# The first two head groups scored from unsplit q and k moved within SBUF, first weight splits at later steps, the rotation behind the merge, second banks for block 0

## The chip, the cores and the metric

The kernel runs on one core of one Trainium2 chip. The metric is the device time of one execution in microseconds (us), as the median of several runs. TensorE (PE) multiplies matrices, VectorE (DVE), ScalarE (ACT) and GpSimd (POOL) work elementwise, SyncE (SP) mainly issues DMAs; PE, DVE, ACT, POOL and SP each run their own queue of instructions in order and wait for one another through semaphores.

## The reference

Eight sequences of 512 tokens with 256 features go through attention with a local window (16 heads of 16 features, rotary position), a residual with a layer norm, and a gated feed-forward network with two hidden layers, another residual and another layer norm:

```python
qkv = x @ Wqkv
q, k, v = jnp.split(qkv, 3, axis=-1)          # each to (8, 16 heads, 512, 16)
q, k = _apply_rope(q, k)                      # q*cos + rotate_half(q)*sin
allowed = (dist <= 0) & (dist >= -(w - 1))    # w = 128
scores = jnp.einsum('bhqd,bhkd->bhqk', q, k) / jnp.sqrt(jnp.float32(d))
weights = jax.nn.softmax(jnp.where(allowed, scores, -jnp.inf), axis=-1)
x = _layernorm(x + out @ Wout)                # out = weights @ v
h = silu(x @ w1.T * s1) * (x @ w2.T * s2)     # 1024 wide, ternary weights
h = gelu(h @ h1.T * sh1)
h = gelu(h @ h2.T * sh2)
x = _layernorm(x + h @ w3.T * s3)
```

All of it is float32.

## The kernel before

**Precision.** A float32 operand of a large product is split into a high part (fp32r, made by ACT) and a low part (the rest, a subtract on DVE or POOL), and the product is three matmuls: high by high, low by high, high by low. For the scores the parts are stacked along the contraction: of one head, q stands as (high, high, low) and k as (high, low, high), three times 16 rows, so that one matmul with 48 rows (`PARTS`) gives all three products.

**Steps.** A block b is one sequence of 512 tokens. The first part of the kernel is a loop over steps T, 16 for each block. In a step four heads' scores of one tile of 128 queries are made (`scores(T)`, L762: two heads at partition 0 and two at partition 64, `r` = 0 and 1; 128 queries by 256 keys each). Four steps make one head group `hg` of four heads, four head groups a block. The steps T = 0 to 23 hold the attention of block 0 (16 steps) and the beginning of that of block 1; from T = 24 (`FFN_AT`) on, the feed-forward network of block b lies in steps 24+16b to 39+16b, three pieces (`UNITS`, L852) a step beside the attention of the blocks that follow. The second part (the second hidden layer, L985 and L919) follows behind the loop.

**A step's chain.** ACT copies the scores of the two `r` to `merged_s` (L1028), DVE takes the masked keys from there (`merge(T)`, COPY_PREDICATED L1275; where there is no earlier tile, an add of the bias, L1270), reduces the row minimum `low` (L1279), ACT makes the exponentials (L1038), DVE the inverse sum (L1299), POOL multiplies (`prob`, L1631), PE transposes (L776), DVE masks the transposed tile (`masks`, L1289 and L1291), PE weighs v (L789). `scores(T+1)` waits for `merge(T)`.

**q and k.** PE makes q and k of a block in two halves `hf` (`project_qk`, L687), each half as A and B, the first and the second half of a head's features. DVE multiplies (`rope_first` for A, L1254 and L1255; `rope_second` for B, L1259 and L1260), POOL adds and subtracts (L1577, L1578), ACT makes the high part (`qk_top`, L1021), POOL the low part (`qk_bottom`, L1588). SP stores the parts to DRAM (`store_high`, `store_low`, L435 and L444) and loads a head group in the stacked order into one of three buffers (`load_qk`, L455). In block 0 half 0 is rotated by DVE alone (`first_rotate`, L1400 and L1401), its low part is made by DVE (L1409), and its head group 0 goes straight to its buffer by 24 small DMAs, 12 on SP's queue and 12 on ACT's (`first_group_high`, `first_group_low`, L396 to L407).

**The shared bank.** The products A and B of q and k, V (v), P (the output projection) and N (the transposes of x ahead of the feed-forward network, L746) use one bank, `ps_misc`, in the order of `MISC`. `misc_free` makes each wait until the use before it has been read; after an A that is the second product of `rope_first` (`rope_read`).

**The weights.** The feed-forward weights come in 12 slots through a ring of three buffers. For block 0 a slot is loaded raw, ACT makes the high part (`weight_top`, L1084), POOL the low part (`weight_bottom`, L1604) in step `RAW_STEP[j] + 1`, and both are stored for the later blocks.

**Order.** Every engine's order is written out by hand in its own loop over T; constants such as `RAW_STEP`, `QK_A` and `TURN_STEP` name the step in which something is done. In DVE's step the order is: inverse, rotation (`rope_first`, `rope_second`), residual, `bx_low` (low part of N), merge, masks, and the rest.

Of the kernel before, what the change touches and what calls it, by code (L numbers as in the profile page):

```python
# [7 lines left out]
ALU = mybir.AluOpType  # L8
# [6 lines left out]
P = 128  # L15
NB = 8
# [33 lines left out]


# [22 lines left out]
RAW_STEP = (3, 6, 9) + tuple(FFN_AT + (4 * j - 6) // 3 for j in range(NRING, SLOTS))  # L74
# [122 lines left out]
def build(nc, x, xT, wqkv, wout, wffn, wh2, w3, s1, s2, sh1, sh2, s3, cos, sin, lower, upper, bias, ident, out):  # L197
    x_v = x.rearrange("(b t p) d -> b p t d", b=NB, t=NT)
    out_v = out.rearrange("(b t p) d -> b p t d", b=NB, t=NT)
    with ExitStack() as ctx:  # L200
# [88 lines left out]
        half1_hi, half1_lo = sb("half1_hi", [P, 2, TB], F32R), sb("half1_lo", [P, 2, TB], F32R)  # L289
        assert cursor[0] <= zone_h0_end  # L290
# [45 lines left out]
        N_CONST = 11  # L336

        const_in, const_set, zero_set = sem("const_in"), sem("const_set"), sem("zero_set")
        wattn_in = [sem("wq0_in"), sem("wq1_in"), sem("wo_in")]
# [7 lines left out]
        v_ready = sem("v_ready")  # L347
# [38 lines left out]
        def qk_count(g):  # L386

            return 64 * (g // NQK + 1) + (20 * 16 if g % NQK == 0 else 0)

        def first_group_high(eng, r):  # L390

            for j in range(2):
                at = HALF * (r + 2 * j)
                lo = SLOT * r
                q, k = qk_hi[at:at + HALF].bitcast(F32), qk_hi[64 + at:64 + at + HALF].bitcast(F32)
                eng.dma_start(qk_s[0][lo:lo + 16, 0, j].bitcast(F32), q).then_inc(qk_in[0], 16)  # L396
                eng.dma_start(qk_s[0][lo + 16:lo + 32, 0, j].bitcast(F32), q).then_inc(qk_in[0], 16)
                eng.dma_start(qk_s[0][lo:lo + 16, 1, j].bitcast(F32), k).then_inc(qk_in[0], 16)
                eng.dma_start(qk_s[0][lo + 32:lo + 48, 1, j].bitcast(F32), k).then_inc(qk_in[0], 16)

        def first_group_low(eng, r):

            for j in range(2):
                at = HALF * (r + 2 * j)
                lo = SLOT * r
                eng.dma_start(qk_s[0][lo + 32:lo + 48, 0, j].bitcast(F32), qk_lo[at:at + HALF].bitcast(F32)).then_inc(qk_in[0], 16)
                eng.dma_start(qk_s[0][lo + 16:lo + 32, 1, j].bitcast(F32),  # L407
                              qk_lo[64 + at:64 + at + HALF].bitcast(F32)).then_inc(qk_in[0], 16)
# [4 lines left out]
        def _(sp):  # L413

            sp.dma_start(wq_f[:, 0], wqkv[:, 0]).then_inc(wattn_in[0], 16)
            sp.dma_start(xT_raw[:], xT[0]).then_inc(xT_in, 16)
# [165 lines left out]
            for T in range(STEP_END):  # L582
# [1214 lines left out]
```

## Time and profile before

| | us |
|---|---|
| median of 3 runs | 1310.13 (1311.02, 1310.13, 1305.74) |
| the profiled execution, its own time | 1305.13 |
| its span | 1303.3 |
| busy in the span: PE, DVE, ACT, POOL | 1247.2, 801.5, 646.5, 535.3 |

The profile is of one execution. Its times begin with its span, so that an instruction at 27.02 starts 27.02 us into it. "Idle before" is the time in which an engine had nothing to run ahead of an instruction, with the releaser that ended it; the granted clock of PE is 1.00 at 2.4 GHz and 0.50 at 1.2 GHz.

### The profile page before, as it was taken

The numbers are of one execution on the slowest core, as the hardware profiler recorded it, in microseconds if no ns is written. First come the engines' busy times: TensorE is split into PE (matmuls) and PEld (weight loads), VectorE is DVE, ScalarE is ACT, GpSimd is POOL, SyncE is SP. The second block draws the span as 40 slices with busy tenths as digits, with TensorE's granted clock in tenths as the row PEclk, the third lists the DMA queues.
The fourth block names the chain that finished last, engine by engine and source line by source line (L and its number), as shares of the span: only waits on it lengthen the run. The fifth ranks groups of instructions, "written<-read, shape, count | busy, mean of one in ns | idle before, by whom it ended". The sixth has DMA issues, their size and how long they took to land.

```text
span 1303.3 us, 21529 instructions
## 1 busy us (share of the span) xinstructions
PE 1247.2 (96%) x7140; PEld 988.3 (76%) x7140; DVE 801.5 (61%) x1498; ACT 646.5 (50%) x1857; POOL 535.3 (41%) x549
## 2 busy tenths in 40 slices
PE   5678999999999999999999999999999999999997
PEld 3445768777777777777777777788888888888886
DVE  5778745764765774775684672417767557557554
ACT  3665654643554564455364462247484373364332
POOL 2553765442452353353254571228734204204201
PEclk8768999999999999999999999999999999999999
DMA  5874599588578579579669977788895674674521
GB/s 142 249 204 97 158 304 314 186 254 272 192 209 296 192 205 307 173 208 300 214 183 311 316 281 250 282 290 309 280 407 169 207 275 157 205 272 159 178 97 49
DMA packets 111134, 298.32 MB, mean 229 GB/s; under 512 B 13552, under 2 KB 22384, under 8 KB 110896
## 3 DMA queue, kind: packets, MB, share of 16 engines
q1 hardware_dynamic: 110736, 296.55, 69.4%
q8 instruction: 58, 0.95, 0.3%
q10 hardware_dynamic: 288, 0.39, 0.1%
q14 instruction: 52, 0.43, 0.1%
HBM read 206.72 MB, written 81.00 MB: 221 GB/s over the span
## 4 chain that ended last, share of the span: by engine, by line
PE 88%; DMA 3%; POOL 3%; SPq 2%; ACT 2%; DVE 1%; issue 1%; ACTq 0%; DVEq 0%; POOLq 0%
PE bank L852 39%; PE bank L985 23%; PE bank L919 7%; PE bank L776 5%; PE bank L789 4%; PE bank L762 4%; PE bank L687 3%; PE bank L707 2%; PE bank L696 1%; POOL ring_lo L1604 1%; DMA ring_raw<-in_wffn 1%; DMA qk_d<-qk_lo 1%; PE bank L746 1%; DMA xT_raw<-in_xT 1%; ACT prob L1038 1%
## 5 line engine op out<-in xcount | busy, mean ns | idle before, releaser
L985 PE MATMUL bank<-op_hi,wc 128*128 128x512 f32 x880 | 281.4, 390 | 0.0
L1631 POOL TENSOR_TENSOR prob<-prob,inv 128x512 f32<-128x512 f32 x128 | 133.0, 1041 | 193.6 <-DVE inv L1299 193.6
L852 PE MATMUL bank<-h_hi,ring_hi 128*128 128x512 f32 x512 | 207.1, 405 | 3.3 <-POOL ring_lo L1604 2.9
L852 PE MATMUL bank<-h_hi,ring_lo 128*128 128x512 f32 x512 | 201.2, 393 | 0.0
L852 PE MATMUL bank<-h_lo,ring_hi 128*128 128x512 f32 x512 | 199.9, 390 | 0.0
L1038 ACT ACTIVATE prob<-merged_s,low 128x128 f32<-128x128 f32 x512 | 198.4, 398 | 0.2 <-DVE low L1279 0.2
L985 PEld LDWEIGHTS bank<-op_hi,wc 128*128 128x128 f32 x880 | 165.5, 188 | 33.4
L1028 ACT ACTIVATE merged_s<-bank 128x256 f32<-128x256 f32 x192 | 63.1, 381 | 253.5 <-PE bank L762 253.3
L985 PE MATMUL bank<-op_lo,wc 128*128 128x512 f32 x440 | 171.9, 391 | 0.0
L1275 DVE COPY_PREDICATED merged_s<-take_s,bank 128x256 f32<-128x256 uint8 x192 | 74.0, 439 | 89.8 <-ACT merged_s L1028 88.5
L1371 DVE TENSOR_TENSOR op_lo<-r,op_hi 128x512 fp32r<-128x512 f32 x112 | 96.7, 868 | 50.1 <-ACT op_hi L1117 49.9
L852 PEld LDWEIGHTS bank<-h_hi,ring_hi 128*128 128x128 f32 x512 | 96.7, 189 | 22.0 <-POOL ring_lo L1604 3.6
L852 PEld LDWEIGHTS bank<-h_hi,ring_lo 128*128 128x128 f32 x512 | 96.4, 188 | 21.5
L1598 POOL TENSOR_TENSOR h_lo<-h_s,h_hi 128x512 fp32r<-128x512 f32 x64 | 82.2, 1296 | 73.7 <-ACT h_hi L1069 73.7
L852 PEld LDWEIGHTS bank<-h_lo,ring_hi 128*128 128x128 f32 x512 | 96.9, 189 | 18.3
L1117 ACT ACTIVATE op_hi<-r 128x512 fp32r<-128x512 f32 x112 | 67.5, 619 | 80.9 <-PE bank L985 78.0
L852 PE MATMUL bank<-bx_hi,ring_hi 128*128 128x512 f32 x256 | 104.3, 408 | 1.4 <-POOL ring_lo L1604 1.4
L776 PE MATMUL bank<-ident_s,prob 128*128 128x128 f32 x512 | 88.3, 298 | 14.9 <-POOL prob L1631 8.3
L1289 DVE COPY_PREDICATED probT<-lower_s,bank 128x512 f32<-128x512 uint8 x128 | 93.7, 732 | 12.7 <-PE bank L776 12.6
L1038 ACT ACTIVATION_READ_ACCUMULATOR prob<-merged_s,low 128x1 f32 x512 | 100.9, 197 | 0.0
L852 PE MATMUL bank<-bx_hi,ring_lo 128*128 128x512 f32 x256 | 100.4, 392 | 0.0
L852 PE MATMUL bank<-bx_lo,ring_hi 128*128 128x512 f32 x256 | 99.8, 390 | 0.0
(135 smaller groups left out, 2487.1 us busy)
## 6 DMA issues: line engine op xcount, KB each, us to landing
ring_hi<-w_hi_d SPq DMA_DIRECT2D x84, 512.0 KB, 5.3
ring_lo<-w_lo_d SPq DMA_DIRECT2D x84, 512.0 KB, 6.5
wc<-wc_d SPq DMA_DIRECT2D x84, 512.0 KB, 3.6
qk_s<-qk_d SPq DMA_DIRECT2D x124, 192.0 KB, 4.9
h_d<-h_s SPq DMA_DIRECT2D x64, 256.0 KB, 5.7
r<-h_d SPq DMA_DIRECT2D x64, 256.0 KB, 5.7
qk_d<-qk_hi SPq DMA_DIRECT2D x28, 512.0 KB, 6.6
wc_d<-wc SPq DMA_DIRECT2D x28, 512.0 KB, 5.3
```

What stands on the lines that cost most here:

```text
L776: mm = pe.transpose(ps_probT[:, c * P:(c + 1) * P], prob[T % NPROB][:, c, :], ident_s[:, :])
L852: mm = pe.matmul(acc[:, :], w, a, start=(first and n == 0), stop=(last and n == 2))
L919: mm = pe.matmul(ps_y[b % 2][t // 2][:, (t % 2) * D:(t % 2 + 1) * D], a, w, start=(u % KH == 0 and t % 2 == 0 and n == 0), stop=(u % KH == ...
L985: mm = pe.matmul(ps_tile[m][:, :], wt, a, start=(o in OPENS and kk == 0 and n == 0), stop=(kk == QK - 1 and n == 2), skip_group_check=True)
L1028: act.activation(merged_s[T % 2][:, r::2, :], ps_score[r][:, :].rearrange("p (h n) -> p h n", h=2)[:, :, P:2 * P], ACT.Copy).then_inc(copi ...
L1038: a = act.activation(prob[T % NPROB][:, c, :], merged_s[T % 2][:, c, :], ACT.Exp, bias=low[T % 2][:, c:c + 1], scale=-1.0, accum_out=total ...
L1117: act.activation(op_hi[O % NOP][:, kk, :], source[o][:, kk, :], ACT.Copy).then_inc(op_high, 1)
L1275: dve.copy_predicated(dst, take_s[:].unsqueeze(1).broadcast_to([P, 2, P]), src).then_inc(merged, 1)
L1289: op = dve.copy_predicated(probT[i][:, :, 0:P], lower_s[:].unsqueeze(1).broadcast_to([P, GH, P]), turned)
L1371: dve.tensor_tensor(op_lo[O % NOP][:, kk, :], source[o][:, kk, :], op_hi[O % NOP][:, kk, :].bitcast(F32), ALU.subtract).then_inc(op_split, 1)
L1598: pool.tensor_tensor(h0_lo[:, m, :], h0_s[m % 2][:], h0_hi[:, m, :].bitcast(F32), ALU.subtract).then_inc(h0_split, 1)
L1631: pool.tensor_tensor(p[:], p[:], inv[T % 2][:].unsqueeze(2).broadcast_to([P, GH, P]), ALU.mult).then_inc(prob_ready, 1)
```

## The change

1. Head groups 0 and 1 of block 0 (`WHOLE` = 2) are scored from the unsplit float32 q and k: 16 rows instead of 48, both operands float32. Half 0 of block 0 is rotated into a new buffer `half0`, and `move_whole` moves it into the group buffers by DMAs within SBUF: group 0 by four on SP's queue and four on ACT's, group 1 by eight on SP's. Its high and low part, their stores and the load of group 1 from DRAM are gone; the counts of the semaphores follow (`halves_made`, `rotated`).
2. In the first rotation DVE does four products and the sum, POOL the difference beside it (`sine_ready`). Some constants are set after both rotations. x and the second weight of block 0 are loaded and split in pieces.
3. The raw weights of slots 0 to 2 are split in steps 8, 13 and 18 instead of 4, 7 and 10. Their low part stays on POOL; that of the slots from 3 on goes from POOL to the end of DVE's step.
4. SP stores the high and the low part of a half of block b > 0 in one step, ahead of the weights and head moves of that step; before, the low part came one step later and behind them.
5. In DVE's step the rotation stands behind `merge(T)`, and `residual` and `bx_low` ahead of it, for all blocks.
6. The second P and the second N of block 0 use two banks of the feed-forward network instead of `ps_misc`, and the parts of the second N are made one step earlier.

```diff
+WHOLE = 2
+MOVES = 8
-RAW_STEP = (3, 6, 9) + tuple(FFN_AT + (4 * j - 6) // 3 for j in range(NRING, SLOTS))
+RAW_STEP = (7, 12, 17) + tuple(FFN_AT + (4 * j - 6) // 3 for j in range(NRING, SLOTS))
...
+        def move_whole(eng, g, r):
             for j in range(2):
+                at, lo = HALF * (GH * g + r + 2 * j), SLOT * r
+                for qk in range(2):
+                    eng.dma_start(qk_s[g][lo:lo + HD, qk, j].bitcast(F32),
+                                  half0[64 * qk + at:64 * qk + at + HALF]).then_inc(qk_in[g], 16)
+
+        def misc_bank(kind, b, n):
+            if b == 0 and n == 1 and kind in "PN":
+                return ps_ffn[0 if kind == "P" else 1]
+            return ps_misc
...
@@ SP
-            sp.wait_ge(qk_high, 1)
-            first_group_high(sp, 0)
-            sp.wait_ge(qk_low, 1)
-            first_group_low(sp, 0)
+            sp.wait_ge(rope_sum, 2)
+            move_whole(sp, 0, 0)
             sp.wait_ge(first_done, 6)
             sp.dma_start(xT_raw[:], xT[1]).then_inc(xT_in, 16)
-            store_high(0, 0)
-            store_low(0, 0)
-            load_qk(0, 1)
+            for r in range(2):
+                move_whole(sp, 1, r)
             store_high(0, 1)
             store_low(0, 1)
...
             for T in range(STEP_END):
+                for hf in range(2):
+                    b = att_block(T, QK_B[hf] + 3)
+                    if b is not None and b > 0:
+                        store_high(b, hf)
+                        store_low(b, hf)
...
-                for hf in range(2):
-                    b = att_block(T, QK_B[hf] + 3)
-                    if b is not None and b > 0:
-                        store_high(b, hf)
-                    b = att_block(T, QK_B[hf] + 4)
-                    if b is not None and b > 0:
-                        store_low(b, hf)
@@ PE, scores(T)
-                        mm = pe.matmul(ps_score[r][:, j * 2 * P:(j + 1) * 2 * P],
-                                       src[lo:lo + PARTS, 0, j, i * P:(i + 1) * P],
-                                       src[lo:lo + PARTS, 1, j, k0:k0 + 2 * P], start=True, stop=True)
+                        rows = slice(lo, lo + (HD if g < WHOLE else PARTS))
+                        q, k = src[rows, 0, j, i * P:(i + 1) * P], src[rows, 1, j, k0:k0 + 2 * P]
+                        if g < WHOLE:
+                            q, k = q.bitcast(F32), k.bitcast(F32)
+                        mm = pe.matmul(ps_score[r][:, j * 2 * P:(j + 1) * 2 * P], q, k, start=True, stop=True)
@@ DVE, the loop over T
+                a = att_block(T, PROJ_STEP[1] + 1)
+                if a is not None:
+                    residual(a, 1)
+                a = att_block(T, TURN_STEP[1] + 1)
+                if a is not None and a > 0:
+                    bx_low(a, 1)
...
+                if T < STEPS * NB:
+                    merge(T)
                 for hf in range(2):
                     a = att_block(T, QK_A[hf] + 1)
                     if a is not None and a > 0:
...
                         rope_second(ps_misc)
-                a = att_block(T, PROJ_STEP[1] + 1)
-                if a is not None:
-                    residual(a, 1)
...
-                if T < STEPS * NB:
-                    merge(T)
...
+                for j in range(NRING, SLOTS):
+                    if T == RAW_STEP[j] + 1:
+                        weight_bottom(j)
@@ POOL, the loop over T
-                for j in range(SLOTS):
+                for j in range(NRING):
                     if T == RAW_STEP[j] + 1:
                         weight_bottom(j)
```

In the order of SP's queue the opening of before has, behind the first three DMAs of group 0 (`qk_s_94` is the buffer of group 0, `qk_s_95` that of group 1):

```order
L399 DMA qk_s_94<-qk_hi 16x1x512
L406 DMA qk_s_94<-qk_lo 16x1x512 [waits qk_low]
L407 DMA qk_s_94<-qk_lo 16x1x512
L406 DMA qk_s_94<-qk_lo 16x1x512
L407 DMA qk_s_94<-qk_lo 16x1x512
L573 DMA xT_raw<-in_xT 128x1024 [waits first_done]
L435 DMA qk_d<-qk_hi 32x2x1024 [waits qk_high]
L435 DMA qk_d<-qk_hi 32x2x1024
L444 DMA qk_d<-qk_lo 32x1024 [waits qk_low]
L444 DMA qk_d<-qk_lo 32x1024
L455 DMA qk_s_95<-qk_d 48x2x512 [waits qk_out]
```

The same place of the changed kernel, SP's queue (`half_133` is `half0`):

```order
L408 DMA qk_s_94<-half_133 16x1x512 x3
L579 DMA xT_raw<-in_xT 128x1024 [waits first_done]
L408 DMA qk_s_95<-half_133 16x1x512 x8
L443 DMA qk_d<-half_hi 64x2x1024 [waits qk_high]
L443 DMA qk_d<-half_hi 64x2x1024
```

The low parts, the stores of half 0 and the load of group 1 through DRAM have left the queue.

On DVE the step T = 55 of before reads (`merged_s_100`, `low_109` and `inv_113` are its buffers; the steps 39, 71, 87 and 103 have the same rows):

```order
L1299 RECIPROCAL inv_113<-total_111 128x4 [waits prob_ready,exp_done]
L1254 TENSOR_TENSOR rope_p<-bank,cos_s 128x512 [waits qk_low,misc_done]
L1255 TENSOR_TENSOR rope_q<-bank,sin_s 128x512
L1275 COPY_PREDICATED merged_s_100<-take_s,bank 128x2x128 [waits copied] x2
L1279 TENSOR_REDUCE low_109<-merged_s_100 128x4 [waits exp_done,merged]
L1289 COPY_PREDICATED probT_104<-lower_s,bank 128x4x128 [waits probT_done,head_done]
L1340 TENSOR_TENSOR bx_lo<-bank,bx_hi 128x512 [waits bx_hi_ready]
```

and of the changed kernel:

```order
L1309 RECIPROCAL inv_113<-total_111 128x4 [waits prob_ready,exp_done]
L1285 COPY_PREDICATED merged_s_100<-take_s,bank 128x2x128 [waits copied] x2
L1289 TENSOR_REDUCE low_109<-merged_s_100 128x4 [waits exp_done,merged]
L1264 TENSOR_TENSOR rope_p<-bank,cos_s 128x512 [waits qk_low,misc_done]
L1265 TENSOR_TENSOR rope_q<-bank,sin_s 128x512
L1299 COPY_PREDICATED probT_104<-lower_s,bank 128x4x128 [waits probT_done,head_done]
L1350 TENSOR_TENSOR bx_lo<-bank,bx_hi 128x512 [waits bx_hi_ready]
```

The two products of the rotation moved from ahead of the merge and its minimum to behind them. PE's order in the same step is the same in both kernels; of before (the last row is N, and `rope_read` counts the products of the rotation):

```order
L762 MATMUL bank<-qk_s_95 128x256 [waits merged] x2
L762 MATMUL bank<-qk_s_95 128x256 x2
L789 MATMUL bank<-probT_106,v_s_98 32x256 [waits mask_done]
L789 MATMUL bank<-probT_106,v_s_98 32x256 x3
L789 MATMUL bank<-probT_107,v_s_98 32x128 x4
L776 MATMUL bank<-ident_s,prob_102 128x128 [waits mask_done,prob_ready]
L776 MATMUL bank<-ident_s,prob_102 128x128 x3
L746 MATMUL bank<-ident_s,x_s 128x128 [waits x1_ready,rope_read]
```

Nothing moved here; what N waits for stands later in DVE's queue.

## Rows read from the trace of the kernel before

**Rows 1.** Stretches: us, PE busy (instructions), granted clock, DMA share, GB/s

```profile
27.02:39.06 12.04, 7.74 (x34) 0.50 0.82 251
...
126.12:236.28 110.16, 105.73 (x627) 0.98 0.77 248
236.28:338.69 102.41, 102.29 (x625) 1.00 0.73 232
```

**Rows 2.** Waits of PE before 215 us: total, times, longest

```profile
PE bank L852 <- POOL ring_lo L1604: 4.3, 3, 2.4
...
PE bank L746 <- DVE bx_lo L1340: 1.5, 1, 1.5
...
PE bank L707 <- DVE x_s L1314: 0.8, 1, 0.8
```

**Rows 3.** Timeline of the opening: start, us, engine, line, [idle before <- releaser]

```profile
13.91 0.68 DVE L1401 TENSOR_TENSOR rope_p<-rope_p,rope_q 128x512 f32<-128x512 f32 x1
...
15.71 1.29 ACTq L396 DMA_DIRECT2D qk_s<-qk_hi  x1
...
24.21 0.72 ACTq L407 DMA_DIRECT2D qk_s<-qk_lo  x1
...
27.02 0.79 PE L762 MATMUL bank<-qk_s 48*128 48x256 f32 x4 [10.00 <-DMA qk_s<-qk_lo]
```

**Rows 4.** Timeline of PE: float32 warm-up (L859), fp32r products, 512 columns each

```profile
5.93 2.74 PE L859 MATMUL bank<-probT 128*128 128x512 f32 x6
...
8.73 0.39 PE L687 MATMUL bank<-xT_lo,wq_hi 128*128 128x512 f32 x1
8.96 0.40 PE L687 MATMUL bank<-xT_hi,wq_lo 128*128 128x512 f32 x1
```

**Rows 5.** Timeline of PE: scores T = 4, weighing of v, scores T = 6 and 16

```profile
39.06 0.50 PE L762 MATMUL bank<-qk_s 48*128 48x256 f32 x4
...
43.02 0.64 PE L789 MATMUL bank<-probT,v_s 128*32 128x256 f32 x8
...
46.85 1.13 PE L762 MATMUL bank<-qk_s 48*128 48x256 f32 x4 [3.19 <-DVE merged_s L1275]
...
90.01 0.80 PE L762 MATMUL bank<-qk_s 48*128 48x256 f32 x4 [4.77 <-DMA qk_s<-qk_d]
```

**Rows 6.** Timeline of block 0's feed-forward network in step T = 31

```profile
178.61 2.36 POOL L1604 TENSOR_TENSOR ring_lo<-ring_raw,ring_hi 128x1024 fp32r<-128x1024 f32 x1 [2.94 <-ACT ring_hi L1084]
...
181.02 0.50 PE L852 MATMUL bank<-h_hi,ring_hi 128*128 128x512 f32 x1 [2.35 <-POOL ring_lo L1604]
```

**Rows 7.** Timeline of DVE: a subtract of 128x1024

```profile
15.72 1.23 DVE L1409 TENSOR_TENSOR qk_lo<-rope_p,qk_hi 128x1024 fp32r<-128x1024 f32 x1 [0.72 <-ACT qk_hi L1021]
```

**Rows 8.** Timeline of step T = 55

```profile
330.88 0.69 DVE L1254 TENSOR_TENSOR rope_p<-bank,cos_s 128x512 f32<-128x512 f32 x1 [1.25 <-PE bank L687]
...
331.31 0.66 ACT L1028 ACTIVATE merged_s<-bank 128x256 f32<-128x256 f32 x2 [4.41 <-PE bank L762]
331.49 0.68 DVE L1255 TENSOR_TENSOR rope_q<-bank,sin_s 128x512 f32<-128x512 f32 x1
...
332.09 0.76 DVE L1275 COPY_PREDICATED merged_s<-take_s,bank 128x256 f32<-128x256 uint8 x2
...
332.49 0.60 PE L746 MATMUL bank<-ident_s,x_s 128*128 128x128 f32 x4
...
332.89 0.69 DVE L1279 TENSOR_REDUCE low<-merged_s 128x4 f32<-128x512 f32 x1
```

**Rows 9.** Timeline, T = 2: a copy and the merge that waits for it

```profile
29.42 0.66 ACT L1028 ACTIVATE merged_s<-bank 128x256 f32<-128x256 f32 x2 [2.36 <-PE bank L762]
29.91 0.77 DVE L1275 COPY_PREDICATED merged_s<-take_s,bank 128x256 f32<-128x256 uint8 x2 [0.51 <-ACT merged_s L1028]
```

**Rows 10.** Stretches around two stops of PE, columns as in Rows 1

```profile
150.97:158.00 7.03, 5.66 (x33) 1.00 0.95 240
182.30:185.70 3.40, 3.40 (x9) 0.50 1.08 360
```

More of the change, by code:

```diff
@@ L432, in store_high @@
                         sp.wait_ge(qk_in[g % NQK], qk_count(g))
-                lo = 32 if n == 0 else 0
-                for rows, parts in ((slice(lo, 64), slice(0, 2)), (slice(64 + lo, 128), slice(0, 3, 2))):
+                for rows, parts in ((slice(0, 64), slice(0, 2)), (slice(64, 128), slice(0, 3, 2))):
                     sp.dma_start(rows_d[hf][rows, parts],
-                                 src[rows].bitcast(F32).unsqueeze(1).broadcast_to([64 - lo, 2, 2, TB])
+                                 src[rows].bitcast(F32).unsqueeze(1).broadcast_to([64, 2, 2, TB])
                                  ).then_inc(qk_out, 16)
             def store_low(b, hf):
-                sp.wait_ge(qk_low, 2 * b + hf + 1)
-                src, lo = half1_lo if b == 0 and hf == 1 else qk_lo, 32 if b == 0 and hf == 0 else 0
-                for rows, part in ((slice(lo, 64), 2), (slice(64 + lo, 128), 1)):
+                sp.wait_ge(qk_low, halves_made(b, hf))
+                src = half1_lo if b == 0 else qk_lo
+                for rows, part in ((slice(0, 64), 2), (slice(64, 128), 1)):
                     sp.dma_start(rows_d[hf][rows, part], src[rows].bitcast(F32)).then_inc(qk_out, 16)
@@ L698, in project_v, with project_out @@
                 return mm
-            def project_out(pair):
+            def project_out(acc, pair):
                 for u in range(2):
@@ L717, in misc_free @@
                 kind, b, n = MISC[no - 1]
+                if b == 0 and n == 1 and kind in "PN":
+                    n = 0
                 if kind in "AB":
@@ L1066, in h0_top @@
                 if b == 0:
-                    act.wait_ge(qk_out, 2 * QK_STORES)
+                    act.wait_ge(qk_out, QK_STORES)
+                    for g in range(WHOLE):
+                        act.wait_ge(qk_in[g], qk_count(g))
                 wait_count(act, ffn_done, UNITS * b)
@@ L1203, in _ @@
                     bx_top(a, 0)
+                    if a == 0:
+                        bx_top(a, 1)
                 for hg in range(NG):
@@ L1403, in _ @@
-            first_rotate(0)
+            for kc in range(KD):
+                dve.wait_ge(x0_hi, kc + 1)
+                dve.tensor_tensor(xT_lo[:, kc], xT_raw[:, kc], xT_hi[:, kc].bitcast(F32),
+                                  ALU.subtract).then_inc(x0_split, 1)
+            for part, cols in enumerate((slice(0, 2 * D), slice(2 * D, 3 * D))):
+                dve.wait_ge(wattn_hi, part + 2)
+                dve.tensor_tensor(wq_lo[:, 1, cols], wq_f[:, 1, cols], wq_hi[:, 1, cols].bitcast(F32),
+                                  ALU.subtract).then_inc(wattn_split, 1)
@@ L1421, in _ @@
                         gating(b, m)
+                a = att_block(T, PROJ_STEP[1] + 1)
+                if a is not None:
+                    residual(a, 1)
+                a = att_block(T, TURN_STEP[1] + 1)
+                if a is not None and a > 0:
+                    bx_low(a, 1)
+                if b is not None:
+                    for m in SILU_EARLY.get(f, ()):
+                        swish(b, m)
+                if T < STEPS * NB:
+                    merge(T)
                 for hf in range(2):
```

163 lines of the change are left out of this document (77 added, 86 removed).

## The prediction, made before the changed kernel was run

> **What bounds the kernel now.** I read the stretches first, since the share of busy time over the whole span hides that the kernel has two regimes. From the second block on PE is never out of work: 102.29 of 102.41 us in a block [rows 1], so that there every stop of PE lengthens the kernel by its whole length. Before that PE is starved. T0 to T3 (the scores' steps 0 to 3) take 12.04 us with 7.74 busy at half the clock, and the feed-forward network of block 0 takes 110.16 where a later block takes 102.41 [rows 1]. The list of PE's waits before 215 us and the timelines then name what PE stood for: 10.00 for the DMAs of the first group, 3.19 at T6 and 4.77 at T16, and smaller ones for the shared bank and the weights' low parts [rows 2, 3, 5, 6]. The change goes at these. What is left to read is where it touches the full regime: the rotation behind the merge, in every block.
>
> **The first scores: 7.4 us earlier.** Before, the rotation ended at 14.59 (13.91 and 0.68), the first of 12 DMAs on ACT's queue was issued at 15.71, the last had been issued at 24.93, and the scores came 2.09 later, at 27.02 [rows 3]. Now POOL makes the difference beside DVE's last work, so one of DVE's two final adds (0.68) falls away and the sum is there between 13.9 and 14.6; I take 14.1. No high part has to be made. Four DMAs on each queue cost 1.29 for the first and 0.72 for each other one [rows 3]: 14.1 + 1.29 + 3 x 0.72 = 17.55, and 2.09 to the scores gives 19.6. The gain is 27.02 - 19.6 = 7.4, with some 0.5 either way. The pieces of x and of the second weight give nothing: the float32 warm-up keeps PE until 8.1, and the x products follow it without a gap [rows 4].
>
> **Scoring in float32: 5.0 us back.** The six records of the warm-up take 2.74, 0.46 each, and a float32 matmul of 512 columns leaves two of them, so 0.91; an fp32r one takes 0.23 (8.73 to 8.96) [rows 4]. A score has 256 columns: 0.46 in float32 at the high clock, alone. Two heads lie at partition 0 and two at partition 64, so whether these run beside each other decides. The nearest row in kind is the weighing of v: four float32 instructions (eight records) on four column groups end within 0.64 [rows 5], where four one behind the other would take 1.83. So a pair is put at 0.6 and a step of four at 1.2, at half the clock at some 2.2; before they took 0.50 at the high clock [rows 5] and about double at the low one. That is 0.7 to 1.1 more a step. T0 to T3 form a chain of scores, copy, merge, scores, in which all of it counts: 4 x 0.9 = 3.6. In T4 to T7 PE has other waits, so I count half of 4 x 0.7 = 1.4. One behind the other the step takes 1.83, or 3.6 at half the clock: 4 x 2.5 + 4 x 1.3 = 15.2 instead of 5.0. A row for two row groups in float32 is not there.
>
> The Trainium skill says (TensorEngine Tiling (Array Packing), Tiling Modes, Key Properties) that different tiles can load weights and multiply in parallel. The rows on the column groups agree with it; no row here shows it for two groups of 16 rows. By it alone a pair would cost one score, 0.46, a step 0.92, and the sum would be some 1.5 us better.
>
> **Waits that go until T24: 7.8 us.** At T6 PE waited 3.19 for a merge behind a copy that ACT could not make, as it stood in the split of a weight that had not landed [rows 5]; with the split in step 8 the weight has long landed. At T16 it waited 4.77 for a group that was loaded from DRAM after its low part had been stored one step later than the high part and behind weights and head moves on SP [rows 5]; the store now stands ahead of these. The second P and N had to wait for the bank, 0.8 and 1.5 [rows 2]; they get their own. Together 10.3. What is late next: x of block 2, whose load stays behind a head move on SP and which DVE splits at T17 (I set 1.5 for it; it can't be less than 0 nor more than the 4.77 that it would eat), and the first N, at T23, which waits for a rotation as described below (1.0). The stores of weights at the new steps stand behind the q and k stores of that step and are needed by no one soon. 10.3 - 1.5 - 1.0 = 7.8; ends 4 and 10.3. So the feed-forward network starts 7.4 - 5.0 + 7.8 = 10.2 earlier.
>
> **Block 0's feed-forward network: 4.0 us.** Three waits for a low part cost 4.3 [rows 2]. POOL takes 2.36 for one [rows 6], DVE 1.23 for the same size [rows 7]. For the longest, PE was free at 178.67 and the high part there at 178.6; from there DVE would be done at 179.85, not 180.97, and the wait is 1.2 instead of 2.35. The others were 1.95 in all; shortened by as much where they are so long, but with DVE's place at the end of its step, I count 1.2 of that. Together 2.3. After the longest wait PE ran at 0.50 for 3.40 [rows 10], half of which is lost; after another stop, of 7.03 - 5.66 = 1.37, the clock stayed at 1.00 [rows 10]. A wait of 1.2 should keep it: 1.7 more, 4.0 in all. DVE now stands still where a high part is late, with the next merge behind it; that reaches PE only after its slack. Ends 0 and 5.5.
>
> **The rotation behind the merge: 14.5 us lost.** In step T55 ACT's copy starts at 331.31; the rotation's products started at 330.88 and 331.49, so the second ended at 332.17; the merge began behind it at 332.09 and the minimum at 332.89; N followed at 332.49 without waiting [rows 8]. N writes the bank that the rotation reads, and PE's queue is in order, so N and all behind it wait for the second product. Now the merge is first. It starts 0.49 behind the copy's start, as at T2 [rows 9], 331.80; the minimum 0.80 later, 332.60 [rows 8]; the two products 0.61 each behind it, 333.21 and 333.82, and the second ends 0.68 later at 334.50 [rows 8]. PE stops for 334.50 - 332.49 = 2.0, and it has nothing else to do. The same rows stand at T39, 71, 87 and 103, in the regime where PE has no idle time to take it up: 5 x 2.0 = 10.2. Whether the clock falls: it didn't after 1.37 and did after 2.35, at 1.7 [rows 10]. 2.0 lies between, so I count half of 5 x 1.7, 4.3; ends 10.2 and 18.7. The other rotations have what waits for them later in the step or in the next step, and the products that follow them on PE leave them that time. What the merge gains by coming earlier is worth nothing there, since PE waits for no merge.
>
> **Sum.** -10.2 - 4.0 + 14.5 = +0.3, against the profiled execution 1305.4. That execution is 5.0 below the median, so I say 1310.
>
> **The rivals.**
> 1. *The clock stays up.* Float32 scores keep PE occupied longer, the gaps of T0 to T3 shrink, and PE may run there at the high clock; half of the 7.74 busy us at 0.50 [rows 1] would come back, 3.9. And stops of 2.0 may be short enough to leave the clock alone, 4.3. Then 0.3 - 3.9 - 4.3 = -7.9: 1302. For it speaks the 1.37 stop; against it that PE still stands from 17 until 19.6 ahead of the scores and that the chain leaves it idle in each step. Chance 0.2.
> 2. *The stop at N is not there.* If the rows of PE between the scores and N took 2 us longer, N would find the bank read. Then the loss of 14.5 goes: 1296. Against it: these rows are in PE's order unchanged, and at T55 they took 1.72, with the copy waiting for the same scores [rows 8]. Chance 0.1.
> 3. *Slower: the scores in float32 run one behind the other.* Then the 5.0 become 15.2 and the sum +10.5: 1321. It decides from a step of four that takes 2.0 us at the high clock or 3.0 at half, since eight such steps cost 6.2 more than I counted. For it speaks that four fp32r scores took 0.50 at T4 [rows 5], little less than 4 x 0.115 for their columns alone, so that nothing is to be seen there of two at a time. Chance 0.2.
>
> **How the numbers follow.** About 0.5%, 6.5 us, is what a measurement of this kernel can tell from no change. My forecast, no change, has 0.5; its own range is 1304 to 1316. Faster are rivals 1 and 2, 0.3; slower is rival 3, 0.2. The range that should hold the time 8 times in 10 reaches to rival 2 and to rival 3: 1296 to 1321.
>
> **What would show it.** In the profile of the changed kernel the first scores should start near 19.6 and T4 near 35; a step of four scores at T4 should take 1.2, or near 2 if they follow one another. The waits of 3.19 at T6 and 4.77 at T16 should be gone and the first piece of the network stand near 116. In the list of PE's waits N (L753) should wait for the second product of the rotation some 2.0 us five times behind 215 us, and stretches of granted clock under 1.00 may stand behind them. I am wrong if PE's busy time in the second block is still the whole block, or if the network of block 0 does not start by some 6 us or more earlier.

## The result, and the profile after

The changed kernel takes 1315.66 us (median of 18 runs, 1310.91 to 1321.44), the kernel before, on the same chips, 1310.36 (18 runs, 1305.61 to 1314.83). The ratio is 1.0038 with a 95% interval of 1.0023 to 1.0052: slower by 0.2 to 0.5%, where no change was forecast. The profiled execution took 1311.97 with a span of 1310.2; that of before 1305.13 and 1303.3, so the two executions differ by 6.8. The time lies inside the range that the prediction gave to "no change" (1304 to 1316), at its upper end; but the prediction also took 0.5% for the least that can be told from no change, and 18 runs of each kernel tell 0.4%.

A table made from the timelines shows where. It gives the start of the scores of step T in the trace, and how much earlier (-) or later (+) that is than before; two kernels of the experiments stand beside:

| T | before | changed | | rotation ahead (e1) | | rotation behind, nothing else (e2) | |
|---|---|---|---|---|---|---|---|
| 0 | 27.02 | 20.97 | -6.05 | 19.97 | -7.05 | 27.86 | +0.84 |
| 4 | 39.06 | 35.81 | -3.25 | 33.80 | -5.26 | 39.85 | +0.79 |
| 8 | 55.51 | 50.90 | -4.61 | 48.88 | -6.63 | 57.70 | +2.19 |
| 16 | 90.01 | 82.65 | -7.36 | 78.17 | -11.84 | 94.81 | +4.80 |
| 24 | 124.63 | 119.68 | -4.95 | 112.43 | -12.20 | 132.19 | +7.56 |
| 39 | 228.35 | 219.65 | -8.70 | 211.18 | -17.17 | 236.88 | +8.53 |
| 56 | 337.61 | 334.55 | -3.06 | 320.43 | -17.18 | 353.54 | +15.93 |
| 72 | 440.01 | 440.17 | +0.16 | 422.83 | -17.18 | 459.61 | +19.60 |
| 120 | 742.64 | 748.48 | +5.84 | 725.46 | -17.18 | 769.47 | +26.83 |

Up to T39 the changed kernel wins 8.7 us, and from there to T120 it loses 14.5. The list of PE's waits of the changed kernel from 215 to 830 us (engine and line, what it waited for, total, times, longest) has the reason as its first row:

```profile
PE bank L753 <- DVE rope_q L1265: 9.4, 5, 1.9
PE bank L861 <- DMA ring_lo<-w_lo_d: 2.1, 2, 1.3
```

Before, the same list held 1.3 us, and nothing for a rotation:

```profile
PE bank L746 <- DVE x_s L1333: 1.0, 1, 1.0
PE bank L852 <- DMA ring_lo<-w_lo_d: 0.3, 1, 0.3
```

The step T39 of the changed kernel, a row of each engine concerned, answers to [rows 8]:

```profile
220.18 0.66 ACT L1036 ACTIVATE merged_s<-bank 128x256 f32<-128x256 f32 x2 [4.40 <-PE bank L773]
220.67 0.78 DVE L1285 COPY_PREDICATED merged_s<-take_s,bank 128x256 f32<-128x256 uint8 x2 [2.17 <-ACT merged_s L1036]
...
222.08 0.68 DVE L1264 TENSOR_TENSOR rope_p<-bank,cos_s 128x512 f32<-128x512 f32 x1
222.68 0.68 DVE L1265 TENSOR_TENSOR rope_q<-bank,sin_s 128x512 f32<-128x512 f32 x1
...
223.41 0.66 PE L753 MATMUL bank<-ident_s,x_s 128*128 128x128 f32 x4 [1.89 <-DVE rope_q L1265]
```

The merge follows the copy by 0.49, the two products follow the minimum, and N starts when the second has ended at 223.36. In the same steps 39, 71 and 103 the kernel loses 2.1 each, in 55 and 87 it loses 3.5. The stretches behind the stop at T39 and around that at T55 (us, PE busy, granted clock, DMA share, GB/s) show the difference:

```profile
223.41:226.00 2.59, 2.59 (x14) 1.00 0.00 0
```

```profile
326.00:328.00 2.00, 0.11 (x2) 0.90 0.00 0
328.00:330.00 2.00, 2.00 (x7) 0.50 0.00 0
330.00:332.00 2.00, 2.00 (x8) 0.74 0.00 0
```

After a stop of the same length the clock stayed at 2.4 GHz in one and fell to 1.2 in the other. At T71 and T103 it stayed at 1.00 too, at T87 it fell to 0.50. Five stops of 2.1, two falls of 1.4 and one wait of 1.1 for a weight are the 14.5.

In the opening the waits of before that the change aims at are gone, and others are there. PE's waits before 215 us:

```profile
PE bank L785 <- DVE probT L1301: 7.3, 7, 1.6
PE bank L785 <- DVE probT L1299: 4.3, 2, 2.1
PE bank L753 <- DVE rope_q L1265: 3.6, 1, 3.6
PE bank L773 <- DMA qk_s<-half: 3.0, 1, 3.0
PE bank L861 <- DVE ring_lo L1378: 2.2, 3, 0.8
PE bank L690 <- DVE rope_q L1265: 2.1, 1, 2.1
```

The wait of 10.0 for the first group is 3.0, that for the low parts 2.2 instead of 4.3 [rows 2], the waits of 3.19 and 4.77 for T6 and T16 [rows 5] are gone. But N waits 3.6 for a rotation at T23, a product B 2.1 for one, and the transposes 4.3 for masks. The timeline of PE shows the four places, that of DVE what stands ahead of the first:

```profile
53.59 0.63 PE L785 MATMUL bank<-ident_s,prob 128*128 128x128 f32 x4 [2.14 <-DVE probT L1299]
...
79.24 0.50 PE L690 MATMUL bank<-xT_hi,wq_hi 128*128 128x512 f32 x1 [2.10 <-DVE rope_q L1265]
85.34 1.09 PE L785 MATMUL bank<-ident_s,prob 128*128 128x128 f32 x4 [2.15 <-DVE probT L1299]
...
117.78 1.97 PE L753 MATMUL bank<-ident_s,x_s 128*128 128x128 f32 x8 [3.58 <-DVE rope_q L1265]
```

```profile
51.53 0.68 DVE L1264 TENSOR_TENSOR rope_p<-bank,cos_s 128x512 f32<-128x512 f32 x1
52.13 0.68 DVE L1265 TENSOR_TENSOR rope_q<-bank,sin_s 128x512 f32<-128x512 f32 x1
52.73 0.71 DVE L1299 COPY_PREDICATED probT<-lower_s,bank 128x512 f32<-128x512 uint8 x1
```

Behind the merge the rotation is not only late for PE; it also stands ahead of the masks, for which PE's transposes wait.

The waits are not the whole loss in the opening. From T8 to T24 the changed kernel and the one with the rotation ahead (e1) took (us, PE busy, granted clock, DMA share, GB/s):

```profile
50.90:119.68 68.78, 50.66 (x341) 0.75 0.64 169
```

```profile
48.88:112.43 63.55, 48.62 (x341) 0.80 0.70 183
```

PE does the same 341 instructions in both. Of the 5.2 us between them 3.2 are time in which it stands, and 2.0 are time in which it works longer, at a lower mean clock.

### The profile page after: what moved, and what is told of

The parts are those of the page before. It is cut to its first block, busy times and chain, and to the rows that moved or that the text cites. A ratio compares the mean times of both kernels' runs of the same rounds, so it can differ in the third digit from the quotient of the medians.

```text
span 1310.2 us, 21588 instructions
## 1 busy us (share of the span) xinstructions
PE 1259.7 (96%) x7172; PEld 996.4 (76%) x7172; DVE 811.9 (62%) x1506; ACT 646.7 (49%) x1858; POOL 516.3 (39%) x542
## 4 chain that ended last, share of the span: by engine, by line
PE 86%; DVE 4%; DMA 2%; SPq 2%; issue 2%; ACT 1%; POOL 1%; ACTq 0%; DVEq 0%; POOLq 0%
PE bank L861 36%; PE bank L995 23%; PE bank L929 7%; PE bank L773 4%; PE bank L785 4%; PE bank L798 3%; PE bank L690 3%; PE bank L710 2%; PE bank L699 2%; DMA ring_raw<-in_wffn 1%; DMA ring_lo<-w_lo_d 1%; PE bank L753 1%; DVE merged_s L1285 1%; ACT merged_s L1036 1%; PE bank L868 1%
```

## Experiments: the place of the rotation

**All rotations ahead again (e1).** In DVE's loop of the changed kernel, nothing else:

```diff
+                for hf in range(2):
+                    a = att_block(T, QK_A[hf] + 1)
...
+                        rope_first(a, hf, ps_misc)
...
+                        rope_second(ps_misc)
                 a = att_block(T, PROJ_STEP[1] + 1)
...
                 if T < STEPS * NB:
                     merge(T)
-                for hf in range(2):
-                    a = att_block(T, QK_A[hf] + 1)
...
-                        rope_first(a, hf, ps_misc)
...
-                        rope_second(ps_misc)
```

> The changed kernel with the rotation of all blocks back ahead of the merge, nothing else. In the profile of the changed kernel the steps T39, 55, 71, 87 and 103 cost 14.5 us against before (2.1, 3.5, 3.2, 3.6, 2.1), with PE waiting 9.4 for the second product of the rotation. Theory A: the rotation behind the merge also costs in the opening, where PE waits 2.1 at 53.6, 2.1 at 79.2, 2.2 at 85.3 and 3.6 at 117.8 for the rotation or for masks behind it; then this kernel is 19 to 23 us faster than the changed one, some 13 to 17 faster than before (ratio 0.987 to 0.990), and T24 stands 8 to 14 us earlier than before instead of 4.95. Theory B: the opening is bound by the amount of DVE's work in any order; then only 14.5 come back, 9 us faster than before (0.993), with T24 still 5 earlier. Theory C: the merge is late again and its wait comes back; then no faster than the changed kernel.

Measured: 1290.87 us (1288.69 to 1294.22), ratio to before 0.9851 (0.9833 to 0.9870). T24 stands 12.20 earlier than before, and from T39 to T120 nothing is lost (table). Theory A, and somewhat more than its 19 to 23 us: 24.5 against the changed kernel by the ratios.

**The kernel before with the rotation behind (e2).**

```diff
-                        rope_first(a, hf, ps_misc)
...
-                        rope_second(ps_misc)
                 a = att_block(T, PROJ_STEP[1] + 1)
...
                 if T < STEPS * NB:
                     merge(T)
+                for hf in range(2):
...
+                        rope_first(a, hf, ps_misc)
...
+                        rope_second(ps_misc)
```

> The kernel before with the rotation of all blocks moved behind the merge, and nothing else of the change. Theory A (stops at N in five steps, and losses in the opening too): 14.5 plus 4 to 8 us, 18 to 23 us slower than before (ratio 1.014 to 1.017). Theory B (only the five stops): 14.5 slower (1.011), T24 at 124.6 as before. If the stops came from another part of the change: within 3 us of before.

Measured: 1333.41 us, ratio 1.0174 (1.0160 to 1.0188), just above the top of theory A. PE's waits of this kernel have N in front:

```profile
PE bank L746 <- DVE rope_q L1255: 12.2, 6, 2.6
```

T24 is 7.6 late, and the five steps lose 17.0 (3.7, 3.7, 3.6, 2.3, 3.7). So both losses come from this one edit, with and without the rest of the change.

**Ahead only from block 3 on (e3).** Blocks 1 and 2 keep the rotation behind the merge; the loop stands twice, first ahead of it, then behind:

```diff
+                    if a is not None and a > 2:
...
                     merge(T)
...
-                    if a is not None and a > 0:
+                    if a is not None and 0 < a < 3:
```

> The changed kernel with the rotation ahead of the merge from block 3 on (T39 and later), and behind it for blocks 1 and 2, whose rotations lie in T7 to T30. Both theories expect the 14.5 us of the five steps back: 9 us faster than before (0.993), T24 at 119.7 as in the changed kernel. The distance to the kernel with all rotations ahead is then what the order costs in the opening: 4 to 8 us in theory A, 0 in theory B.

Measured: 1297.84 us, ratio 0.9901 (0.9886 to 0.9916). From T39 to T120 its trace loses 0.4, and to e1 are missing 0.0050, 6.6 us: nearly all of it the price of the order in the opening, which theory B had at 0. Theory B falls.

**Only the A of the first half ahead (e10).**

```diff
+                a = att_block(T, QK_A[0] + 1)
+                if a is not None and a > 0:
+                    dve.wait_ge(misc_done, MISC_NO["A", a, 0] + 1)
+                    rope_first(a, 0, ps_misc)
                 a = att_block(T, PROJ_STEP[1] + 1)
...
-                    if a is not None and a > 0:
+                    if a is not None and a > 0 and hf == 1:
```

> The changed kernel with one product pair put ahead of the merge again, that of A of the first half (the one whose bank the first N waits for in T23, 39, 55, 71, 87 and 103); the rotations of A of the second half and of both B stay behind the merge. Theory: the stop of PE in the steps from T39 on is that bank alone, so T39 to T120 loses nothing against before, as in the kernel with all rotations ahead; in the opening the waits at 53.6 and 117.8 go and those at 79.2 (B waits for the bank) and 85.3 (masks behind the rotation) stay, so that some 4 of the 7 us stay lost there: 1294 to 1296. Rival: the other rotations behind the merge also cost in each block; then T39 to T120 still loses 1 us or more a block and the time is over 1300.

Measured: 1301.67 us, ratio 0.9922 (0.9895 to 0.9949). The place was right, the size was not. From T39 to T120 the trace loses 1.2 (-8.41 to -7.17), so the steady stops do hang on that one pair of products; PE's list behind 215 us has no rotation left:

```profile
PE bank L861 <- DMA ring_lo<-w_lo_d: 1.7, 2, 1.2
PE bank L753 <- DVE x_s L1343: 1.0, 1, 1.0
```

But the opening keeps all of its loss, not 4 of 7: T39 is 8.4 earlier than before (8.7 in the changed kernel) and not 17.2 as in e1. The waits at T8 and T23 fell to those of e1, as expected, but from T8 to T39 PE stands for 20.8 us, against 20.5 in the changed kernel and 16.8 in e1. So the A of the second half and both B, which stayed behind the merge, are enough for the loss. How it divides among them was not tried.

## Experiments: the other parts, undone one by one from e1

| undone | median | ratio to before (interval) |
|---|---|---|
| nothing (e1) | 1290.87 | 0.9851 (0.9833 to 0.9870) |
| later raw splits (e5) | 1294.13 | 0.9874 (0.9853 to 0.9896) |
| stores together and first (e6) | 1304.82 | 0.9964 (0.9946 to 0.9981) |
| low parts of slots from 3 on by DVE (e7) | 1295.87 | 0.9885 (0.9867 to 0.9904) |
| difference of the first rotation on POOL (e8) | 1291.51 | 0.9854 (0.9838 to 0.9870) |
| second banks (e9) | 1294.41 | 0.9870 (0.9839 to 0.9901) |

The traces of one code differ by up to 1.6 us in the start of T0 before any of these edits acts (19.97 to 21.60), so differences of traces are taken from T8 on.

**Raw splits (e5).**

```diff
-RAW_STEP = (7, 12, 17) + tuple(FFN_AT + (4 * j - 6) // 3 for j in range(NRING, SLOTS))
+RAW_STEP = (3, 6, 9) + tuple(FFN_AT + (4 * j - 6) // 3 for j in range(NRING, SLOTS))
```

> The kernel with all rotations ahead of the merge, and the raw weights of slots 0 to 2 split in steps 4, 7 and 10 again. I put 3.2 us on the split that stood ahead of the score copies at T5 (PE's wait at T6 in the kernel before). If that holds, T24 comes 3 us later than with the later splits and the time is 3 us longer; if DVE's amount of work bounds T4 to T24 by now, the wait is taken up there and the difference is under 1 us.

The intervals of e1 and e5 overlap. In the trace the step to T6 lost nothing, and from T8 to T24 it lost 0.5. From T24 to T39 it lost another 2.0, of which 1.5 lie in the step from T24 to T25: behind a wait of 2.17 for the same rotation as in e1, PE ran at 0.50 for 6.8 us here and for 3.4 in e1. So the 3.3 of the medians is not the wait that I had priced either. The wait that I had priced did not come back: the rows are ACT's split of slot 0 in the kernel before and in e5.

```profile
44.92 1.06 ACT L1084 ACTIVATE ring_hi<-ring_raw 128x1024 fp32r<-128x1024 f32 x1 [3.61 <-DMA ring_raw<-in_wffn]
```

```profile
38.47 1.04 ACT L1094 ACTIVATE ring_hi<-ring_raw 128x1024 fp32r<-128x1024 f32 x1
```

In e5 it doesn't wait for its load. SP issues the raw weights at 31.17 there and at 38.98 before, since the stores and the load of half 0 are no longer ahead of them. So the gain at T6 belongs to the move within SBUF as much as to the later split; either one is enough: e11 below has the later split without the move, and its step from T5 to T6 takes 2.1, where it took 5.3 before.

**The order of the stores (e6).**

```diff
             for T in range(STEP_END):
-                for hf in range(2):
-                    b = att_block(T, QK_B[hf] + 3)
-                    if b is not None and b > 0:
-                        store_high(b, hf)
-                        store_low(b, hf)
...
                 if T == 2:
                     load_qk(0, 2)
+                for hf in range(2):
+                    b = att_block(T, QK_B[hf] + 3)
+                    if b is not None and b > 0:
+                        store_high(b, hf)
+                    b = att_block(T, QK_B[hf] + 4)
+                    if b is not None and b > 0:
+                        store_low(b, hf)
```

> The kernel with all rotations ahead of the merge, and SP's stores of the low parts one step later and behind weights and head moves again, as before. I put 4.8 us on the wait at T16 that this order caused. In the kernel with all rotations ahead T16 comes 11.8 us earlier than before, 4.8 of it between T15 and T16; the wait should come back and the time be 4 to 6 us longer. Rival: the gain at T16 came from the earlier high and low parts themselves; then the difference is under 1.5 us.

Measured 13.9 longer, much more than expected. At T16 the wait came back; three rows of e6, of SP and PE:

```profile
68.85 4.18 SPq L452 DMA_DIRECT2D qk_d<-qk_lo  x2
75.89 3.65 SPq L463 DMA_DIRECT2D qk_s<-qk_d  x8
...
81.92 0.80 PE L775 MATMUL bank<-qk_s 48*128 48x256 f32 x4 [2.33 <-DMA qk_s<-qk_d]
```

But that is 2 of 11 us between T8 and T120: it loses as much at T19, 3.7 between T32 and T33 in the network of block 0, and from T80 on another 3; from there to 830 us PE waits 3.2 in all for low parts of weights from DRAM. The 3.7 lie where before had its longest wait for a low part: DVE makes it in e6, but ACT waits 3.5 for the raw weight, PE 2.07 for the low part, and the clock falls. My step saw one place of an order that acts in every block.

**Low parts on POOL (e7).**

```diff
@@ DVE
-                for j in range(NRING, SLOTS):
-                    if T == RAW_STEP[j] + 1:
-                        weight_bottom(j)
@@ POOL
-                for j in range(NRING):
+                for j in range(SLOTS):
                     if T == RAW_STEP[j] + 1:
                         weight_bottom(j)
```

> The kernel with all rotations ahead of the merge, and the low parts of the weight slots from 3 on made by POOL again. From T24 to T39 that kernel gains 5.0 us on before (I had put 4.0 on DVE's quicker subtract and the clock behind it). If the gain is the subtract's, PE waits for POOL's low parts again by some 4 us and T39 comes 4 to 5 us later, the time as much longer. Rival: the gain comes from SP's order of weights and stores; then less than 1.5 us.

Measured 5.0 longer, and from T24 to T39 the trace loses 4.7. PE's waits of e7 between T24 and T39 against the same row of e1:

```profile
PE bank L861 <- POOL ring_lo L1627: 5.0, 3, 3.0
```

```profile
PE bank L861 <- DVE ring_lo L1378: 1.8, 2, 1.0
```

**POOL's help in the first rotation (e8).**

```diff
+                dve.wait_ge(sine_ready, hf + 1)
+                dve.tensor_tensor(dst[:, 0, :], rope_p[:, 0, :], rope_q[:, 0, :], ALU.subtract).then_inc(rope_sum, 1)
...
-                pool.tensor_tensor(dst[:, 0, :], rope_p[:, 0, :], rope_q[:, 0, :], ALU.subtract).then_inc(rope_sum, 1)
```

> The kernel with all rotations ahead of the merge, and both differences of block 0's rotation on DVE (as in the kernel before) instead of on POOL beside it. In the changed kernel DVE's sum took 1.29 us beside POOL's difference (1.29), where the same sum took 0.68 alone. Theory: the two engines slow each other, so that POOL's help gives nothing; T0 within 0.3 us of the kernel with POOL's help, and the time within 1 us. Rival: the help is real; T0 comes 0.6 later.

No difference in the time. The end of the rotation with POOL (e1) and without it (e8), timelines:

```profile
12.59 0.68 DVE L1420 TENSOR_TENSOR rope_p<-bank,cos_s 128x512 f32<-128x512 f32 x1
12.76 1.29 POOL L1711 TENSOR_TENSOR half<-rope_p,rope_q 128x512 f32<-128x512 f32 x1 [6.44 <-DVE rope_q L1419]
13.31 1.29 DVE L1422 TENSOR_TENSOR half<-rope_p,rope_q 128x512 f32<-128x512 f32 x1
...
14.63 3.45 ACTq L408 DMA_DIRECT2D qk_s<-half  x4
```

```profile
13.90 0.68 DVE L1422 TENSOR_TENSOR half<-rope_p,rope_q 128x512 f32<-128x512 f32 x1
14.49 0.68 DVE L1424 TENSOR_TENSOR half<-rope_p,rope_q 128x512 f32<-128x512 f32 x1
...
15.21 3.45 ACTq L408 DMA_DIRECT2D qk_s<-half  x4
```

From the first product to the move it is 3.84 with POOL (10.79 to 14.63) and 3.72 without (11.49 to 15.21). DVE's sum takes 1.29 beside POOL's difference and 0.68 alone. DVE's product ahead of it in e1, which has one operand in the bank, overlaps POOL's difference too and keeps 0.68.

**Second banks (e9).**

```diff
-            if b == 0 and n == 1 and kind in "PN":
-                return ps_ffn[0 if kind == "P" else 1]
             return ps_misc
```

> The kernel with all rotations ahead of the merge, and the second P and N of block 0 in the shared bank again. I put 0.8 and 1.5 us on the two waits for that bank. If they come back in full, the kernel is 2 to 2.5 us longer than with the two banks (ratio to before some 0.987); if the steps T22 to T24 are bound by DVE's residual, norm and low parts, less than 1 us.

By the medians 3.5 longer, by ratios 2.5 with overlapping intervals; the trace has the waits of 1.5 (for `bx_lo`) and 0.8 (for `x_s`) back and loses 1.6 from T8 to T24. Up to T39 it loses 4.1; of the rest 1.7 is waits for low parts of weights (3.5 after T24, where e1 has 1.8), which are not waits for these banks. This agrees with the price of 2.3 and doesn't prove it.

**The price of float32 scores (e4).** From e1, the scores of groups 0 and 1 as one fp32r matmul of 16 rows (less exact scores for these two groups):

```diff
-                        if g < WHOLE:
-                            q, k = q.bitcast(F32), k.bitcast(F32)
```

> The kernel with all rotations ahead, and head groups 0 and 1 of block 0 scored by one fp32r matmul of 16 rows instead of a float32 one (the scores of these two groups are less exact; it prices the float32 matmul). In the changed kernel a step of T0 to T3 holds PE for 2.1 to 2.4 us at half the clock and 1.1 to 1.4 in T4 to T7, where before it was 1.1 and 0.5. If the float32 scores are on the path, T4 comes 3 to 4 us earlier than with float32, and T24 2 to 5 earlier; if the opening is bound by DVE, T24 moves by less than 1.

Measured: 1287.93 us, ratio 0.9825 (0.9810 to 0.9840), 3.4 less than e1 by the ratios. The steps T1 and T5 of the changed kernel and T1 and T5 of e4:

```profile
23.62 2.40 PE L773 MATMUL bank<-qk_s 16*128 16x256 f32 x8 [0.58 <-DVE merged_s L1280]
...
41.22 1.13 PE L773 MATMUL bank<-qk_s 16*128 16x256 f32 x8
```

```profile
22.31 1.12 PE L771 MATMUL bank<-qk_s 16*128 16x256 f32 x4 [0.58 <-DVE merged_s L1278]
...
35.80 0.50 PE L771 MATMUL bank<-qk_s 16*128 16x256 f32 x4
```

A step of four costs 1.13 at the high clock and 2.40 at half, 0.6 and 1.3 more than in fp32r. From T0 to T24 e4 takes 88.3 (20.93 to 109.27), e1 92.5, so that 4.1 of the price is on the path. It lies elsewhere than I put it: 1.8 from T0 to T4 (2.8 by the changed kernel, whose T0 ran at half the clock too) and 3.7 from T4 to T8, of which 1.4 come back until T24. At T4 PE ran at half the clock in e1 and was back at the high one soon after the start of T4 in e4; the clock from T4 to T8 was 0.83 and 0.96. T4 of e1, then of e4:

```profile
33.80 2.08 PE L773 MATMUL bank<-qk_s 16*128 16x256 f32 x8
```

```profile
33.00 0.79 PE L771 MATMUL bank<-qk_s 16*128 16x256 f32 x4
```

**The three edits of order alone, on the kernel before (e11).**

```diff
-RAW_STEP = (3, 6, 9) + tuple(FFN_AT + (4 * j - 6) // 3 for j in range(NRING, SLOTS))
+RAW_STEP = (7, 12, 17) + tuple(FFN_AT + (4 * j - 6) // 3 for j in range(NRING, SLOTS))
@@ SP, ahead of the weights
+                for hf in range(2):
+                    b = att_block(T, QK_B[hf] + 3)
+                    if b is not None and b > 0:
+                        store_high(b, hf)
+                        store_low(b, hf)
@@ DVE, the end of the step
+                for j in range(NRING, SLOTS):
+                    if T == RAW_STEP[j] + 1:
+                        weight_bottom(j)
@@ POOL
-                for j in range(SLOTS):
+                for j in range(NRING):
```

> The kernel before with three edits of order alone: the later raw weight splits, the low parts of slots from 3 on by DVE, and both stores of q and k in one step ahead of the weights. The scoring from split parts and the shared bank stay, the rotation stays ahead of the merge. By undoing them one by one these three were worth 3.3, 5.0 and 13.9 us. If the moved and unsplit q and k gain what I forecast (7.4 less 5.0) and the banks 2.3, this kernel is some 5 us longer than the one with all rotations ahead: 1295 to 1297. If the three are worth as much here as there: 1309.6 - 22.2 = 1287.4, and the move of q and k is worth nothing. If the stores only matter because block 0 starts earlier: above 1300.

Measured: 1297.06 us, ratio 0.9887 (0.9862 to 0.9912). These three are worth 1.1% without any new buffer; the unsplit scores, the banks and the loads in pieces add 0.0036, 4.7 us, as forecast in sum. Singly undone from e1 they cost 3.3, 5.0 and 13.9, more than together here: they are not additive.

**N of block 0 in a third bank (e12).** From e1, to take away the last wait for a rotation, 2.2 at T23:

```diff
-            if b == 0 and n == 1 and kind in "PN":
-                return ps_ffn[0 if kind == "P" else 1]
+            if b == 0 and kind == "N":
+                return ps_ffn[2 - n]
+            if b == 0 and n == 1 and kind == "P":
+                return ps_ffn[0]
```

> The kernel with all rotations ahead of the merge, and the first N of block 0 in a bank of its own too (at T23 PE still waits 2.2 there for the second product of the rotation that reads the shared bank). Without that wait N can start when x is normalised, some 1.2 us earlier by that kernel's trace (109.2 instead of 110.5); the scores at T24 follow N. So T24 comes 1 to 2 us earlier against T23, and the time is 1 to 2 us shorter (ratio to before 0.984); if the low parts on DVE bound T24, no difference.

Measured: 1295.11 us, ratio 0.9883 (0.9863 to 0.9903): not faster, with an interval that just overlaps e1's. T24 does come 1.46 earlier against T23, and the step from T24 to T25 takes 9.97 instead of 7.15. Two stretches of that step in e12:

```profile
117.00:119.00 2.00, 1.80 (x4) 0.53 0.05 18
119.00:121.00 2.00, 2.00 (x7) 0.62 0.83 287
```

In e1 PE ran at 1.00 from 115 on; here the clock was low later. The wait for the rotation is gone, but others stand in its place: 0.91 for x at N, 0.61 for the merge at T24, 0.95 for masks and 0.45 for the low part of N, 2.9 in all where e1 has 2.17. Whether the clock's fall belongs to this version or to this execution stays open, so e1 is the best version measured.

## Why the prediction was wrong, point by point

- **The five stops: right.** 2.0 each were forecast, PE waited 1.9 and lost 2.1; half of the falls of the clock were counted, at 1.7, two of five came, at 1.4. 14.5 in all were forecast for T39 to T120 and 14.5 measured, of which 1.1 is a weight's wait; that the sums agree to a tenth is luck (5 x 2.0 is 10.0 and not the 10.2 that the prediction wrote). Rival 2, that the stop would not be there, fell at once. Rival 1, that the clock would stay up, fell in its first half: T1 to T3 took 2.40 each, at half the clock.
- **Block 0's network: right.** 4.0 forecast, 3.75 measured in the changed kernel, 4.7 by e7. But the quicker subtract is not enough by itself: with the stores in the old order 3.7 of it are lost again (e6), since the raw weight then lands too late.
- **The first scores: 7.4 forecast, 6.05 measured** (7.05 in e1, from the same code). The move was issued 0.5 later than I put it in e1, since POOL's help gives nothing (e8); the rest is the later start of the products in this execution.
- **Float32: 5.0 forecast, 3.4 to 4.1 measured (e4).** The pairs run beside each other as the column groups did, 1.13 where 1.2 was put and 2.40 where 2.2. The Trainium skill's statement (TensorEngine Tiling (Array Packing), Tiling Modes, Key Properties) that different tiles can multiply in parallel agrees with it, though a pair costs more than one score alone would (0.46). Rival 3 fell (its 6.2 for eight slower steps is 6.4 by its own terms). The sum was right partly by luck: T0 to T4 cost 1.8 to 2.8 and not 3.6, T4 to T8 3.7 and not 1.4, since the clock rose later, and 1.4 came back (e4).
- **The waits until T24: the step that failed.** I counted 10.3 gained, 1.5 for x and 1.0 for "the first N, at T23, which waits for a rotation", 7.8 in all; with the 1.4 of float32 that I put there, T4 to T24 should have gained 6.4. The gain is there: from T4 to T24 e1 gained 6.9, with the float32 scores in it. The 1.5 for x did not come: no wait of PE before 215 us is for the parts of x, in e1 or in the changed kernel. The changed kernel gained 1.7. I had worked out what the later rotation does to N in the steady blocks and then booked it for the opening at a single place, with the sentence that "the other rotations have what waits for them later in the step or in the next step". That holds where PE's queue is full (e10 has no wait for a rotation behind 215 us). In the opening DVE has little idle time (busy for 57.2 of the 68.8 us from T8 to T24), PE's transposes wait for the masks eight times in that stretch, and the rotations of blocks 1 and 2 stand ahead of them, or hold the bank that PE's next product wants: 2.14, 2.10, 2.15 and 3.58 at four places, and PE runs at a lower clock besides. The order costs 6.6 us there (e3 against e1) and 7.6 up to T24 in e2, where I had 1.0. These 5 to 6 us are the difference between the forecast and the time. By the prediction's own sign, a network of block 0 that starts less than some 6 us earlier, it was wrong: 10.2 were forecast, T24 came 4.95 earlier.
- Two sizes within that step were right only in sum. The 3.19 at T6 goes with the move alone too (e5), and the order of the stores is worth 14 and not 4.8, undone from e1 (e6).
- The remaining 1.0 of the 6.8 lies behind T120, where nothing was changed; e2's trace has 0.9 there too. It was not looked into.

## What to carry to other kernels

An edit that moves work within one engine's queue has to be priced at every place where that work recurs, against what waits behind it there, and separately for the stretches where the engine that is waited for is starved and where it is full. In a full stretch look for the instruction that reuses the bank or buffer that the moved work reads: its wait, and what the clock loses behind it, is the price, once a block. And one edit of a bundle can hide what the others are worth: here one edit of six cost 24.5 us, and without it the same change is 1.5% faster than before instead of 0.4% slower.

## What the runs showed of the hardware

- A DVE sum of 128x512 float32 with both operands in SBUF took 1.29 us while POOL did a difference of the same size (1.29), and 0.68 alone, so that sharing two such operations between the engines gained nothing.
- After stops of PE of the same length, 1.9, the granted clock fell to 1.2 GHz in two steps of five and stayed at 2.4 in three. In e2, with stops of 1.9 on average (9.6 in five), it fell in four of five.
- A score of 16 rows took the same time in fp32r as one of 48 rows (0.50 for four at the high clock, 1.12 at half), and in float32 a little more than twice as much (1.13 and 2.40).
